# Reordering the gaps of the state loops and the entry of the second layer in a fused two-layer kernel

## The chip, the cores and the metric

One core of a Trainium2 chip runs the whole kernel in one launch. The metric is the time of an execution in microseconds (us) on the device; the times below are three runs of the kernel before the change, and one more execution was profiled. TensorE multiplies matrices, VectorE (DVE) and GpSimd (POOL) work element by element, ScalarE (ACT) evaluates functions, SyncE (SP) issues transfers.

## What is computed

Two layers over x of 4 batches, 1,024 tokens and 128 features, each `x = x + s * silu(f)` on the layer-normalised x.

- Layer 0, s: a state-space mixer. 256 inner channels come from a projection, a causal convolution of 4 taps and a SiLU (`xc`); `dt = softplus(xc W_dt + b_dt)`; B and C are 16 columns each from `xc`. For each channel and each of 16 states `h_t = exp(dt A) h_(t-1) + dt B x` runs over the tokens, and `y = sum over states of h C`. y is normalised over the channels, scaled, a skip `xc * D` added, multiplied by `silu(z)` and projected to 128.
- Layer 0, f: a router picks one of 8 experts for each token (512 tokens at most per expert); each expert is a 128x128 matrix with a bias.
- Layer 1, s: attention of 16 heads of width 8 with rotary position on q and k. Layer 1, f: 8 experts that each choose 256 tokens by a top-k over router probabilities, found by a bisection on the bits of the threshold.

## The kernel before

Every engine's program is written out by hand, in one function for each engine, with semaphores (`S(name)`) for every dependence; an engine does its instructions strictly in that order, and a wait holds all that stands behind it.

**State loop** (`units`, once for each batch b). A unit n is one state of one half of the channels, 32 in a batch, on tiles of 128x1024. GpSimd makes `dt*x*B` (`state_in`, L501) into a ring of four buffers, ScalarE `exp(dt*A)` into PSUM (`decay`, L705), VectorE runs the scan (L1137) and multiplies by C (`times_c`, L1144), for which TensorE spreads C over the partitions with a one-hot product (`spread_c`, L1682); in each fourth unit TensorE turns h (L1698) and ScalarE multiplies (L857). TensorE adds the states up in PSUM (L1716, L1707).

**Gap between two batches.** Behind unit 31, while y of batch b is finished, the next batch's dt, B and C are made. VectorE adds the conv taps (L1124), centres y (`centre`, L1216), makes dt for each channel half (`rounded_exp` L1182, `step_sizes` L1188 to L1193, `first_dtx` L1199), scales y (`scale_y`, L1224), adds the skip (L1234) and multiplies by z (L1240, both in `mix`). C is kept as three bf16 parts (`first_parts`, `second_parts` L1204, `other_parts` L758, `third_parts` L1210). ScalarE evaluates the conv SiLU (`conv_out`, L718), z's SiLU (`z_silu`), gates (`out_gates`, L842), the squares of y (`y_squares`, L811), softplus from Abs, Exp, Ln and Relu (L723 to L739) and `y_scale`. TensorE does the products by W_dt (`dt_first`, `dt_half`), W_x (`bc_proj`, L1675), the mean and variance of y (L1756, L1764) and `out_proj` (L1776), which ScalarE copies out (`keep_s`, L827). The order of ScalarE in the gap ends:

```python
                logs_and_exps()
                y_squares(b, 0)
                y_squares(b, 1)
                if more:
                    step_parts(b + 1)
                    keep_s(b)
```

**Experts of layer 0**, in the first gap (b = 0), behind all of the above: TensorE turns the gathered tokens (`turn_slots`), ScalarE copies them into `slot_T` (`keep_slots`, L836), TensorE multiplies (`expert`, L1797), VectorE adds the bias (`slot_outs`, L1247). `slot_T` and the bias `b_e0` lie in z's buffer, so both wait for the end of `mix`; SP loads the bias there (L381) and then stores the outputs.

**Entry of layer 1**, behind the fourth loop: VectorE normalises the new x (`normalise`, L1099; batch 0 ahead of `scale_y`, 1 to 3 behind `mix`), TensorE turns it (`turn1`, L1610) and does `logits1` (L1897) and q's and k's projections (`project`, L1824). GpSimd turns q (`front(0, 0)`, L572 to L596) and then adds v's bias (`values`, L601); VectorE turns k (L1354 to L1365), does the router (L1107 to L1115), ten bisection steps (L1382 to L1394, with TensorE) and then takes maxima of scores (L1477). SP stores and reloads the parts of q and k meanwhile.

## Time and profile before

| | us |
|---|---|
| three runs | 1741.87, 1739.86, 1742.65; median 1741.87 |
| the profiled execution, its own time | 1742.24 |
| its span, first to last instruction | 1740.4 |
| state loops and gaps: first scan, last scan begin | 72.8, 612.5 |
| VectorE busy in the span | 1369.0 (79%) |
| TensorE busy in the span | 1401.5 (81%) |

All starts are microseconds from the start of the span. The profile gives busy time and, for each instruction, how long its engine stood idle before it and who released it; a group "x8" is eight instructions in a row. The gaps are where VectorE runs no scan: from about 177 to 228.8, 333 to 373, 476 to 517 and, at the end, from 618 to the first maxima at 699.4.

### The profile page before, as it was taken

Reading aid. Unit: us, or ns where it says so; the run is one execution under the profiler, and the core shown is the slowest. Engines: PE = TensorE matmul, PEld = TensorE weight load, DVE = VectorE, ACT = ScalarE, POOL = GpSimd, SP = SyncE. Lnnn points to the kernel's source line nnn. Section 1 sums busy time; section 2 is a strip of 40 time slices with the busy share of each in tenths; the row PEclk is TensorE's granted clock in tenths of the full one; section 3 lists DMA queues with packets and bytes.
Section 4 is the critical chain, followed back from the end, with each engine's and each line's share of the span. In section 5 each row is a group of like instructions: output and inputs, shape, how many; then the busy total and the mean of one; then the engine's idle time right before and its main releaser. Section 6 shows DMA issues by size and latency. Waiting matters only on the chain.

```text
span 1740.4 us, 21211 instructions
## 1 busy us (share of the span) xinstructions
PE 1401.5 (81%) x7736; PEld 581.0 (33%) x7736; DVE 1369.0 (79%) x2233; ACT 1004.5 (58%) x1255; POOL 697.6 (40%) x425
## 2 busy tenths in 40 slices
PE   4778778957958865668898888888999989899866
PEld 2534444434434434222222232322333232333211
DVE  7599789889979988997888866878777878778611
ACT  4355655665576551005766757666656766566786
POOL 0399359858529822003412235322255322221220
PEclk9699889989989996558989989999999999999988
DMA  8353455244225414000312113121213211210120
GB/s 250 113 171 137 127 179 177 76 138 169 86 73 171 145 40 146 1 20 2 104 32 40 15 22 100 29 44 32 44 13 98 50 25 32 43 32 9 20 62 24
DMA packets 76259, 134.54 MB, mean 77 GB/s; under 512 B 10806, under 2 KB 44598, under 8 KB 76054
## 3 DMA queue, kind: packets, MB, share of 16 engines
q1 hardware_dynamic: 61564, 116.41, 21.5%
q0 software_dynamic: 14592, 16.79, 5.3%
q8 instruction: 61, 1.00, 0.3%
q14 instruction: 42, 0.34, 0.1%
HBM read 107.35 MB, written 32.11 MB: 80 GB/s over the span
## 4 chain that ended last, share of the span: by engine, by line
PE 37%; DVE 29%; issue 14%; ACT 13%; POOL 5%; DMA 2%; SPq 0%; POOLq 0%; DVEq 0%; ACTq 0%
DVE top L1477 11%; PE ps L1994 10%; PE ps L1972 6%; ACT big L978 6%; DVE h_ring L1137 5%; PE ps L1982 4%; POOL h_ring L501 4%; PE ps L2043 4%; PE ps L2053 3%; DVE hc_ring L1144 3%; PE ps L1824 2%; DVE places L1457 2%; PE ps L1716 1%; PE ps L1707 1%; ACT hc_ring L857 1%
## 5 line engine op out<-in xcount | busy, mean ns | idle before, releaser
L1477 DVE TENSOR_REDUCE top<-ps 128x1 f32<-128x512 f32 x1024 | 646.2, 683 | 189.0 <-PE ps L1972 185.6
L978 ACT ACTIVATE big<-ps 128x1024 f32<-128x1024 f32 x512 | 493.6, 1027 | 321.9 <-PE ps L1982 320.2
L501 POOL TENSOR_TENSOR h_ring<-dtx,b_ring 128x1024 f32<-128x1024 f32 x128 | 305.1, 2400 | 199.4 <-DVE dt_ L1190 88.0
L1972 PE MATMUL ps<-k_op,q_op 48*128 48x512 bf16 x1024 | 279.0, 413 | 79.9 <-DVE top L1477 73.2
L1137 DVE TENSOR_TENSOR_SCAN h_ring<-ps,h_ring 128x1024 f32<-128x1024 f32 x128 | 289.4, 2278 | 13.6 <-ACT ps L705 6.9
L1994 PE MATMUL ps<-big,v_grp 128*32 128x512 f32 x2048 | 289.5, 639 | 4.7 <-ACT o_T L986 4.0
L636 POOL DMA_INDIRECT acc_dram<-y_out,row x64 | 100.7, 1574 | 421.8 <-DVE y_out L1523 381.9
L1982 PE MATMUL ps<-q_op,k_op 51*128 51x512 bf16 x1024 | 206.5, 402 | 53.9 <-ACT big L978 38.6
L1972 PEld LDWEIGHTS ps<-k_op,q_op 48*128 48x128 bf16 x1024 | 66.2, 94 | 395.9 <-DVE top L1477 324.9
L705 ACT ACTIVATE ps<-dt_,a_neg 128x1024 f32<-128x1024 f32 x128 | 143.1, 1128 | 94.5 <-DVE h_ring L1137 92.1
L1716 PE MATMUL ps<-hc_ring,ident 128*128 128x512 f32 x384 | 185.8, 608 | 0.0
L1144 DVE TENSOR_TENSOR hc_ring<-h_ring,ps 128x1024 f32<-128x1024 f32 x96 | 114.8, 1195 | 5.3 <-PE ps L1682 5.3
L1982 PEld LDWEIGHTS ps<-q_op,k_op 51*128 51x128 bf16 x1024 | 50.9, 96 | 161.2 <-ACT big L978 119.0
L1682 PE MATMUL ps<-bc,pick 96*128 96x512 bf16 x192 | 58.5, 386 | 45.1 <-DVE hc_ring L1144 24.5
L1716 PEld LDWEIGHTS ps<-hc_ring,ident 128*128 128x128 f32 x384 | 72.2, 196 | 60.6 <-issue 49.8
L572 POOL TENSOR_TENSOR rot<-rot,cos 128x1024 f32<-128x1024 f32 x6 | 14.1, 2353 | 191.0 <-ACT rot L963 191.0
L624 POOL DMA_INDIRECT x_rows<-xn_dram,row x64 | 66.8, 1043 | 50.3 <-DVE row L1467 31.5
L857 ACT ACTIVATE hc_ring<-ps,c_cols 128x128 f32<-128x128 f32 x256 | 69.6, 384 | 17.2 <-PE ps L1698 17.2
L1698 PE MATMUL ps<-ident,h_ring 128*128 128x128 f32 x256 | 38.5, 298 | 46.7 <-DVE hc_ring L1144 46.7
L2053 PE MATMUL ps<-w,hid 128*128 128x128 f32 x512 | 73.9, 292 | 0.0
L1994 PEld LDWEIGHTS ps<-big,v_grp 128*32 128x32 f32 x2048 | 41.9, 110 | 94.8 <-issue 85.1
L2053 PEld LDWEIGHTS ps<-w,hid 128*128 128x128 f32 x512 | 63.6, 197 | 17.5 <-issue 11.8
(238 smaller groups left out, 1638.0 us busy)
## 6 DMA issues: line engine op xcount, KB each, us to landing
b_ring<-b_dram SPq DMA_DIRECT2D x128, 512.0 KB, 3.9
q_op<-ops_dram SPq DMA_DIRECT2D x32, 192.0 KB, 3.6
k_op<-ops_dram SPq DMA_DIRECT2D x32, 192.0 KB, 4.5
ops_dram<-qk_parts SPq DMA_DIRECT2D x7, 768.0 KB, 3.6
w<-in_w POOLq DMA_DIRECT2D x16, 256.0 KB, 3.8
ops_dram<-qk_parts SPq DMA_DIRECT2D x7, 512.0 KB, 4.5
x_all<-in_x SPq DMA_DIRECT2D x4, 512.0 KB, 6.6
xn_all<-slots_dram SPq DMA_DIRECT2D x4, 512.0 KB, 6.1
```

Of the source, the lines that this page charges most:

```text
L501: nc.gpsimd.tensor_tensor(h_sb[i], dtx[:, h], b_sb[i], ALU.mult).then_inc(S("bx_ready"), 1)
L636: gp.indirect_dma_start(out=acc_dram, out_offset=bass.IndirectOffsetOnAxis(ap=row[:, 2 * e + blk, b:b + 1].bitcast(U32), axis=0), in_=y_ou ...
L705: A(banks(2 * (n % 2), 2), dt_[:, h], ACT.Exp, scale=a_neg[:, s:s + 1]).then_inc(S("decay_ready"), 1)
L978: A(big[r % 2][:, 2 * pair:2 * pair + 2].rearrange("p j c -> p (j c)"), banks(bank, 2), ACT.Exp, scale=HD ** -0.5).then_inc(S("exp_done"), 1)
L1137: V.tensor_tensor_scan(h_sb[i], banks(2 * (n % 2), 2), h_sb[i], 0.0, ALU.mult, ALU.add).then_inc(S("scanned"), 1)
L1144: V.tensor_tensor(hc_sb[n % 2], h_sb[n % 4], banks(4, 2), ALU.mult).then_inc(S("hc_ready"), 1)
L1477: V.tensor_reduce(top2[:, c, h * NBLK + k:h * NBLK + k + 1], b_, AX_X, ALU.max).then_inc(S("top_done"), 1)
L1716: m = M(ps[:, 6 + c, :], ident[:], hc_sb[n % 2][:, cols[c]], start=(s == 0), stop=(s == NS - 1), skip_group_check=True)
L1972: M(bank("top_done", n + 1), q_op[r, o, k * P:(k + 1) * P], k_op[r, o, cols[c]], start=True, stop=True).then_inc(S("s_ps"), 1)
L1982: m = M(ps[:, bk + j, :], k_op[rr, o, k * P:(k + 1) * P], q_op[rr, o, cols[c]], start=True, stop=True)
L1994: m = M(ps[32 * j:32 * j + 32, 3, :], v_grp[G % 2][:, k, j, :], big[r % 2][:, j, :], start=(k == 0), stop=(k == NBLK - 1), skip_group_chec ...
L2053: m = M(ps[:, down_bank[0], j * P:(j + 1) * P], hid[:, q, j * P:(j + 1) * P], w2[u // 2 % 2][:, q, :], start=(q == 0), stop=(q == 3))
```

## The change

- ScalarE, in a gap: the conv SiLU of the first half and half of z's SiLU go ahead of y's second half; the squares of y go from in front of `step_parts` into it, behind the first half's softplus; `y_scale` goes to its end; rows 64 to 128 of C's parts are copied by one instruction (parts now at rows 0, 64, 96 of 128). `keep_s(b)` goes into the next loop, between its second and third decay.
- TensorE: the first input projection of the next batch one unit earlier; in the gap `dt_first` of one half ahead of the mean, the rest interleaved; the experts ahead of `out_proj`, and the first `spread_c` of the next batch ahead of `out_proj` too.
- VectorE: `second_parts` and the second half's step sizes ahead of `scale_y`; `third_parts` ahead of `mix`; two of the expert sums ahead of `mix`, six behind.
- GpSimd: the first product of a batch waits until the skip sum of `mix` is done.
- Experts: `slot_T` lies in `hc_ring`, `b_e0` has its own buffer and is loaded with the parameters at the start.
- Entry of layer 1: 1/std by Ln and Exp on ScalarE in place of Sqrt and a reciprocal; batches 0 to 2 normalised ahead of `scale_y`; k projected ahead of `out_proj` and turned before the last x is made; q projected behind `out_proj`; the last batch normalised behind the first part of k.

The diff, cut to its core:

```diff
@@ buffers and loads
-PARTS = 96
+PARTS = 128
+PART_ROWS = (0, 64, 96)
-        slot_T = [zs[:, 0, i * HALF:(i + 1) * HALF] for i in range(2)]
-        b_e0 = zs[:, 1].rearrange("p (e d) -> p e d", e=E)
+        slot_T = [hc_ring[:, 0, i * HALF:(i + 1) * HALF] for i in range(2)]
...
-            (w_out[:], t["w_out"]), (w_e0[:], t["w_e0"]), (wg1[:], t["wg1"]),
+            (w_out[:], t["w_out"]), (w_e0[:], t["w_e0"]),
+            (b_e0[:].rearrange("p e d -> p (e d)"), t["b_e0"].partition_broadcast(P)), (wg1[:], t["wg1"]),
...
-                    sp.wait_ge(S("mix_ready"), 2)
-                    sp.dma_start(b_e0.rearrange("p e d -> p (e d)"), t["b_e0"].partition_broadcast(P)).then_inc(S("b_e0_loaded"), 16)
@@ gpsimd, state_in
-                    pool.wait_ge(S("dt_step"), 6 * b + 5)
-                    pool.wait_ge(S("yvar_ps"), 2 * b)
+                    if b:
+                        pool.wait_ge(S("yvar_ps"), 2 * b)
+                        pool.wait_ge(S("yd_ready"), 2 * b)
+                    else:
+                        pool.wait_ge(S("dt_step"), 5)
@@ gpsimd, front
-                pool.wait_ge(S("qk_ready"), 4 * b + 2 * i + 2)
+                pool.wait_ge(S("qk_ready"), 4 * b + 2 * i + 2 if b else 4)
@@ scalar
-                A(bc[32:64, :], rest[32:64, :], ACT.Copy)
-                A(bc[64:96, :], rest[64:96, :], ACT.Copy).then_inc(S("b_rows_ready"), 1)
+                A(bc[64:, :], rest[64:, :], ACT.Copy).then_inc(S("b_rows_ready"), 1)
...
                 dt_relu(b, 0)
-                if b == 1:
-                    y_scale(b - 1)
+                y_squares(b - 1, 0)
+                y_squares(b - 1, 1)
                 keep_b_rows(b)
                 first_parts(b)
-                if b > 1:
-                    y_scale(b - 1)
...
                 dt_relu(b, 1)
+                y_scale(b - 1)
                 other_parts(b)
...
                     if n == 1:
+                        if b:
+                            keep_s(b - 1)
                         keep_c_cols(b)
...
-                A(std[:, part], mv[:, part, 1], ACT.Sqrt, bias=eps_col[:]).then_inc(S("std_ready"), 1)
+                A(std[:, part], mv[:, part, 1], ACT.Ln, bias=eps_col[:]).then_inc(S("std_ready"), 1)
+                act.wait_ge(S("std_ready"), n)
+                A(rstd[:, part], std[:, part], ACT.Exp, scale=-0.5).then_inc(S("rstd_ready"), 1)
...
                 table(ACT.Silu)
+                if more:
+                    conv_out(b + 1, 0)
+                    z_silu(b, 0)
                 keep_second_y(b)
                 if more:
-                    conv_out(b + 1, 0)
-                z_silu(b, 0)
+                    conv_out(b + 1, 1)
+                else:
+                    z_silu(b, 0)
                 z_silu(b, 1)
-                if more:
-                    conv_out(b + 1, 1)
                 for g in ((), (0,), (1, 2), (3,))[b]:
                     out_gates(g)
-                if not more:
-                    std1(slice(0, 3 * NBLK), 3)
                 logs_and_exps()
-                y_squares(b, 0)
-                y_squares(b, 1)
                 if more:
                     step_parts(b + 1)
-                    keep_s(b)
                 else:
+                    rstd1(slice(0, 3 * NBLK), 3)
+                    y_squares(b, 0)
+                    y_squares(b, 1)
                     y_scale(b)
...
             keep_xnT(0)
+            keep_qk(0, 2)
+            keep_qk(0, 3)
             keep_qk(0, 0)
             keep_qk(0, 1)
-            A(rsum[:, 0, 0:1], eps_col[:], ACT.Sqrt)
             keep_xnT(1)
-            std1(slice(3 * NBLK, None), 4)
-            keep_qk(0, 2)
-            keep_qk(0, 3)
+            rstd1(slice(3 * NBLK, None), 4)
@@ vector
                 if not more:
-                    inverses([0, 1, 2], 3)
-                    normalise(0, xn1[0])
+                    dve.wait_ge(S("rstd_ready"), 3)
+                    for early in range(B - 1):
+                        normalise(early, xn1[early])
                 if more:
                     rounded_exp(b + 1, 0)
                     step_sizes(b + 1, 0)
                     first_dtx(b + 1)
-                scale_y(b)
-                mix(b)
-                if more:
                     second_parts(b + 1)
                     rounded_exp(b + 1, 1)
                     step_sizes(b + 1, 1)
+                scale_y(b)
+                if more:
                     third_parts(b + 1)
                 if b == 0:
-                    slot_outs()
-            normalise(1, xn1[1])
+                    slot_outs(range(2))
+                mix(b)
+                if b == 0:
+                    slot_outs(range(2, E))
+
+            dve.wait_ge(S("qk_ready"), 2)
+            dve.wait_ge(S("w1_loaded"), N_LOADS1)
...
             last_x()
             dve.wait_ge(S("x1_ready"), B + 1)
             stats(B - 1)
             variances([B - 1], 2 * B)
-            normalise(2, xn1[2])
-            inverses([B - 1], 4)
+            dve.wait_ge(S("vector_step"), 14)
+            V.tensor_scalar(k_parts[:, 0], rot_k[0], 1.0, None, ALU.mult).then_inc(S("vector_step"), 1)
+            dve.wait_ge(S("rstd_ready"), 4)
             normalise(B - 1, xn1[B - 1])
...
@@ tensor
-                    if last and b < B - 1:
+                    if n == UNITS0 - 3 and b < B - 1:
                         x_proj(b + 1, 0)
...
+            first_spread(0)
             for b in range(B):
                 units(b)
                 more = b < B - 1
-                y_mean(b)
                 if more:
-                    dt_first(b + 1)
+                    dt_first(b + 1, 0)
+                y_mean(b, 0)
+                if more:
                     dt_half(b + 1, 0)
-                if b == 0:
-                    y_var(b)
+                y_mean(b, 1)
                 if more:
                     bc_proj(b + 1)
-                if b:
-                    y_var(b)
-                if more:
+                    dt_first(b + 1, 1)
                     dt_half(b + 1, 1)
-                if not more:
-                    turn1(0)
-                    pe.wait_ge(S("xnT_ready"), B + 1)
-                    pe.wait_ge(S("sq_ready"), 4 * B)
-                    project(0, 0)
-                    project(0, 1)
-                out_proj(b)
+                y_var(b)
                 if b == 0:
                     turn_slots(0)
...
+                if more:
+                    first_spread(b + 1)
+                else:
+                    turn1(0)
+                    pe.wait_ge(S("xnT_ready"), B + 1)
+                    pe.wait_ge(S("sq_ready"), 4 * B)
+                    project(0, 2)
+                    project(0, 3)
+                out_proj(b)
...
+            project(0, 0)
+            project(0, 1)
             turn1(1)
             pe.wait_ge(S("yn_ready"), 2 * B + 2)
             logits1(0)
-            project(0, 2)
-            project(0, 3)
```

## Rows read from the trace of the kernel before

**Rows 1.** The profile page: shares of the final chain; one group (busy us, mean ns).
```profile
PE 37%; DVE 29%; issue 14%; ACT 13%; POOL 5%; DMA 2%; SPq 0%; POOLq 0%; DVEq 0%; ACTq 0%
...
L501 POOL TENSOR_TENSOR h_ring<-dtx,b_ring 128x1024 f32<-128x1024 f32 x128 | 305.1, 2400 | 199.4 <-DVE dt_ L1190 88.0
```

**Rows 2.** Windows: busy us of each engine, then granted TensorE clock (1.00 is 2.4 GHz).
```profile
341.00:353.00 12.00, 12.00 (x29) 5.10 (x28) 4.89 (x6) 11.85 (x18) 7.12 (x7) 1.00 0.17 44
...
657.00:666.00 9.00, 8.96 (x29) 6.87 (x30) 8.89 (x37) 1.46 (x3) 0.00 (x0) 0.50 0.36 103
```

**Rows 3.** VectorE in order of time, second gap (start, us, what, idle before).
```profile
332.28 1.28 DVE L1124 SCALAR_TENSOR_TENSOR xc<-ps,chan,xc 128x1023 f32<-128x1023 f32 x1 [2.94 <-ACT xc L713]
...
349.89 0.69 DVE L1182 TENSOR_SCALAR hc_ring<-b_ring 128x1024 f32<-128x1024 f32 x1 [6.61 <-ACT b_ring L730]
...
358.25 2.73 DVE L1234 SCALAR_TENSOR_TENSOR y<-y,chan,skip 128x512 f32<-128x512 f32 x4
...
367.53 1.22 DVE L1193 TENSOR_TENSOR dt_<-dt_,relu 128x1024 f32<-128x1024 f32 x1
368.79 3.25 DVE L1210 TENSOR_TENSOR bc<-rest,bc 32x1024 bf16<-32x1024 f32 x1
372.95 4.47 DVE L1137 TENSOR_TENSOR_SCAN h_ring<-ps,h_ring 128x1024 f32<-128x1024 f32 x2 [0.91 <-ACT ps L705]
...
384.13 1.22 DVE L1144 TENSOR_TENSOR hc_ring<-h_ring,ps 128x1024 f32<-128x1024 f32 x1 [1.22 <-PE ps L1682]
```

**Rows 4.** ScalarE in order of time, second gap.
```profile
342.02 2.43 ACT L842 ACTIVATE xn_all<-xn_all,g_tok 128x128 f32<-128x128 f32 x8
344.47 1.28 ACT L688 ACT_TABLE_LOAD   x1
345.77 2.00 ACT L811 ACTIVATE h_ring<-y 128x1024 f32<-128x1024 f32 x2
```

**Rows 5.** TensorE in order of time, second gap.
```profile
346.17 3.60 PE L1675 MATMUL ps<-xc,w_x 128*96 128x512 f32 x8
...
364.43 6.28 PE L1776 MATMUL ps<-w_out,y 128*128 128x128 f32 x32 [9.52 <-DVE rest L1204]
```

**Rows 6.** ScalarE, then VectorE in order of time, first gap.
```profile
185.05 1.06 ACT L718 ACTIVATE xc<-xc 128x1024 f32<-128x1024 f32 x1 [0.37 <-DVE xc L1124]
...
218.61 1.29 DVE L1247 TENSOR_TENSOR xn_all<-ps,zs 128x512 f32<-128x512 f32 x2 [3.86 <-DMA zs<-in_b_e]
...
225.93 0.69 DVE L1247 TENSOR_TENSOR xn_all<-ps,zs 128x512 f32<-128x512 f32 x1 [0.64 <-PE ps L1797]
...
228.84 4.47 DVE L1137 TENSOR_TENSOR_SCAN h_ring<-ps,h_ring 128x1024 f32<-128x1024 f32 x2 [1.27 <-ACT ps L705]
```

**Rows 7.** VectorE, GpSimd, TensorE in order of time, last gap and entry of layer 1.
```profile
635.84 2.36 DVE L1224 TENSOR_TENSOR y<-y,yrstd 128x1024 f32<-128x1024 f32 x2 [6.37 <-ACT yrstd L820]
...
643.03 13.95 DVE L1099 TENSOR_SCALAR xn_all<-x_all,mv,rstd 128x128 f32<-128x128 f32 x8
...
661.65 2.11 DVE L1099 TENSOR_SCALAR xn_all<-x_all,mv,rstd 128x128 f32<-128x128 f32 x8
...
667.50 0.91 DVE L1345 MEMSET v_grp<- 128x1024 f32 x1 [0.16 <-issue]
...
678.77 0.41 DVE L1107 TENSOR_REDUCE m<-ps 128x32 f32<-128x256 f32 x1
...
642.29 3.04 POOL L572 TENSOR_TENSOR att<-att,cos 128x1024 f32<-128x1024 f32 x1 [32.71 <-ACT attT L963]
...
642.03 3.84 PE L1776 MATMUL ps<-w_out,y 128*128 128x128 f32 x32 [1.04 <-DVE y L1240]
657.04 1.97 PE L1610 MATMUL ps<-ident,xn_all 128*128 128x128 f32 x8 [11.16 <-DVE xn_all L1099]
658.80 3.42 PE L1897 MATMUL ps<-wg,xnT_all 128*128 128x8 f32 x16
```

**Rows 8.** VectorE in order of time, ahead of the first state loop.
```profile
56.90 0.42 DVE L1107 TENSOR_REDUCE m<-ps 128x32 f32<-128x256 f32 x1 [11.37 <-PE ps L1624]
```

More of the change, by code:

```diff
@@ L1240, in mix, with slot_outs @@
                     V.tensor_tensor(y[:, :, cols[c]], y[:, :, cols[c]], zs[:, :, cols[c]], ALU.mult).then_inc(S("mix_ready"), 1)
-            def slot_outs():
-                dve.wait_ge(S("b_e0_loaded"), 16)
-                for e in range(E):
+            def slot_outs(es):
+                for e in es:
                     dve.wait_ge(S("slot_out_ps"), e + 1)
@@ L1328, in _ @@
                     step_sizes(b + 1, 1)
+                scale_y(b)
+                if more:
                     third_parts(b + 1)
                 if b == 0:
-                    slot_outs()
-            normalise(1, xn1[1])
+                    slot_outs(range(2))
[4 more added lines that the diff above has]
+            dve.wait_ge(S("w1_loaded"), N_LOADS1)
+            V.tensor_tensor(rot_k[0], rot_k[0], cos[:], ALU.mult)
+            V.tensor_tensor(rot_k[1], rot_k[1], sin[:], ALU.mult).then_inc(S("vector_step"), 1)
+            dve.wait_ge(S("vector_step"), 13)
+            V.tensor_tensor(rot_k[0], rot_k[0], rot_k[1], ALU.add).then_inc(S("vector_step"), 1)
             last_x()
@@ L1647, in z_proj, with dt_first @@
                 i.then_inc(S("z_ps"), 1)
-            def dt_first(b):
+            def dt_first(b, h):
                 pe.wait_ge(S("xc_ready"), 2 * b + 1)
-                for h in range(NH2):
-                    pe.wait_ge(S("conv_done"), 3 * (2 * b + h + 1))
-                    for c in range(2):
-                        M(ps[:, 2 * h + c, :], w_dt[:, 0, h * P:(h + 1) * P], xc[:, 0, cols[c]],
-                          start=True, stop=False, skip_group_check=True)
+                pe.wait_ge(S("conv_done"), 3 * (2 * b + h + 1))
+                for c in range(2):
+                    M(ps[:, 2 * h + c, :], w_dt[:, 0, h * P:(h + 1) * P], xc[:, 0, cols[c]],
+                      start=True, stop=False, skip_group_check=True)
             def dt_half(b, h):
@@ L1747, in units, with first_spread, y_mean @@
                         sum_states(n0 + n)
-            def y_mean(b):
+            def first_spread(b):
+                pe.wait_ge(S("parts_ready"), b + 1)
+                if b:
+                    pe.wait_ge(S("sq_ready"), 4 * b)
+                else:
+                    pe.wait_ge(S("slot_row_ready"), 1)
+                spread_c(UNITS0 * b)
+            def y_mean(b, c):
                 pe.wait_ge(S("y0_ready"), b + 1)
                 pe.wait_ge(S("hc_ready"), UNITS0 * (b + 1) + 4)
-                for c in range(2):
-                    pe.wait_ge(S("y_ready"), 2 * b + c + 1)
-                    for k in range(NH2):
-                        i = M(ps[:, 4 + c, :], mean_w[:], y[:, k, cols[c]], start=(k == 0), stop=(k == NH2 - 1))
-                    i.then_inc(S("ymean_ps"), 1)
+                pe.wait_ge(S("y_ready"), 2 * b + c + 1)
+                for k in range(NH2):
+                    i = M(ps[:, 4 + c, :], mean_w[:], y[:, k, cols[c]], start=(k == 0), stop=(k == NH2 - 1))
+                i.then_inc(S("ymean_ps"), 1)
             def y_var(b):
@@ L1847, in _ @@
             x_proj(0, 1)
-            dt_first(0)
+            dt_first(0, 0)
+            dt_first(0, 1)
             dt_half(0, 0)
@@ L2142, in host_constants @@
     for s in range(NS):
-        for g in range(3):
-            pick[32 * g + NS + s, s, :] = 1.0
+        for row in PART_ROWS:
+            pick[row + NS + s, s, :] = 1.0
     unused = B * T + np.arange(B * NBLK)[None, :] * P + i[:, None]
```

44 lines of the change are left out of this document (18 added, 26 removed).

## The prediction

> **What bounds the kernel now.** I read the chain that ended last first: no engine owns it [rows 1]. In the stretch changed here it runs through the four state loops, the gaps between them and the entry of layer 1. Inside the loops VectorE is full, so a gap's price is VectorE's time from its last product to its next scan. Then VectorE's order of time in the second gap [rows 3]: it stands 2.94 us ahead of the first tap and 6.61 us until ScalarE's exp arrives (349.89), then works almost without a break until the scan at 372.95. ScalarE's order there [rows 4] shows why the exp is late: gate SiLUs 2.43, a table load 1.28 and squares 2.00 stand ahead of it. TensorE is full at granted clock 1.00 from 341 to 353 [rows 2], then idle 9.52 us until the output product [rows 5]. The first gap is longer: the expert sums begin at 218.61, after a 3.86 us wait for their bias load, and the scan at 228.84 comes behind the last of eight [rows 6]. In the entry of layer 1 a batch's eight normalises (2.11 us alone) take 13.95 us, exactly while GpSimd turns q; TensorE stands until 657.04 and then runs at clock 0.50 [rows 2, 7].
>
> **Second and third gap.** *Input projection one unit earlier.* It lets the first tap follow at once; of the 2.94 us some 0.4 is given back, since the projection now stands ahead of one pick product on TensorE. The second conv half and its SiLU end 2.4 us earlier, at about 339.6 in place of 342.0 (the gates' start [rows 4]). *Exps ahead of squares.* From the gates' start to the exp's end took 349.89 - 342.02 = 7.87 us. The squares' 2.00 go, half of z's SiLU (1.0, as one of the two squares) comes in: 6.9, so the exp ends at 346.5, 3.4 us earlier [rows 3, 4]. The squares are only moved. From here ScalarE is the bound: Ln, Relu, two squares, two row copies, Abs, Exp and Ln of the second half are nine passes of about 1.0, so the second Ln ends at 355.5. VectorE then does three step additions (1.22 each), the scaling 2.36 [rows 7], the third part 1.2 and the skip sum 2.73: 365.5 [rows 3]. The old order had the second step sizes last; now y's chain is last.
>
> *The added wait of GpSimd.* Its first product now waits until the skip sum is done; behind it are the next products, the second dt·x and the row gathers, and the first scan waits for it. It thus meets the two last mix products, which read two SBUF tensors. The trace shows that case: after one such VectorE instruction GpSimd wins, and the next VectorE instruction stands. The third part took 3.25 behind the addition at 367.53, which took 1.22 [rows 3]; q's first multiplication took 3.04 in place of 2.4 behind the last mix product, whose successor, a normalise, then stood [rows 1, 7]. So: product 1.2, one GpSimd product 2.4 [rows 1], product 1.2: scan at 370.3 instead of 372.95, **2.7 us** gained. Between no hold and this lie 2.4 us; I take the hold.
>
> *At the loop's entry.* The output product goes behind the first pick product, and ScalarE's copy of it stands between the second and third decay; behind that wait are c's columns, every later decay and the turned unit. With 6.28 us for the product [rows 5] the third scan waits some 0.5 us; against that, the 1.22 us wait at 384.13 [rows 3] goes, since the turn now starts earlier against the scans. Net +0.6: 3.3 for the second gap, and as much for the third, whose longer gate step stands in both orders: **6.6**. The one copy of rows 64 to 128 in place of two saves 1.0 of ScalarE and is in the chain above. Operands of 128 rows in place of 96 stream the same columns: nothing.
>
> **First gap.** No gates here, so TensorE binds behind the conv SiLU, which ended at 186.1 [rows 6] and now at 183.7. Twelve products remain on it (dt second half, second mean, b and c, dt twice, at 0.9 each: 3.60 for four [rows 5]): 194.6. Abs, Exp, Ln 3.1; step additions 3.7, scaling 2.4, third part 1.2, two expert sums 1.4, skip sum 2.7, product 1.2, GpSimd 2.4, product 1.2: 213.9. Six experts are left: sums of two 1.4, then four rounds of 1.33 (the spacing ahead of 225.93 [rows 6]): the scan at 220.6 instead of 228.84, **8.2 us**. The first experts hide behind the step work of ScalarE and VectorE. The bias load moves to the start, one more 512 KB transfer in SP's queue, where VectorE idles 11.37 us on the router's logits before it needs any of these loads [rows 8]: nothing; without that cover, at most the 3.86 seen here. SP also loses a wait that held back the next b loads.
>
> **Entry of layer 1.** Two table loads become one, so the squares start 1.0 us earlier: 1.28 [rows 4] less one more Exp of few columns, which I put at 0.3 (between nothing and a full pass of 1.0). In the trace the next instruction starts 0.02 us behind the load [rows 4]. The Trainium skill (ScalarE: Activation LUTs, What ACT_TABLE_LOAD costs) counts a drain as well, 2.66 us for a switch; by that the sum below would be 1.4 larger, and this trace does not agree. The two normalises moved ahead (4.2 us) lie in VectorE's 6.37 us idle ahead of the scaling [rows 7]: free; uncovered they would cost those 4.2. The mix ends at 642.0. k's cos, sin and sum take 3.7 more; last_x, stats and aggregates 4.7 (656.98 to 661.65 before): 650.4. But q is projected behind the output product: 641.0 + 3.84 [rows 7] + four products 3.6 + one copy 1.1 + 0.3, so GpSimd starts at 649.9 in place of 642.29. It works 13.7 (642.29 to 656.7, less the 0.7 it stood), then v's bias 2.4: 666.0. Now the **last** batch's normalise collides: first part of k and eight normalises, one per GpSimd instruction, end at 666.6. k's three other parts (3.7 at most) and the memsets (two of 0.91 [rows 7] and five small, 2.6) end at 672.9. TensorE, idle since v, is again at 0.50: turn 1.97 and two logits of 3.42 [rows 7] give 675.5. The router begins there, not at 678.77: **3.2 us**. Bounds: no collision, about 17; each normalise also holding GpSimd, 2.1 less. I take the row, which is this very collision. q's parts come 7.6 us later; ten bisection steps hide that from the operand loads, or it would cost as much.
>
> **The sum.** 8.2 + 6.6 + 3.2 = 18.0. Everything behind the router shifts with it: bisection, then VectorE's maxima. From the profiled 1742.24 that is 1724.2; that run lies 0.37 over the median of 1741.87, so **1723.9**. 3.5 us (0.2%) is what a measurement of this kernel can tell from no change.
>
> **Rivals.** *(a) Slower: TensorE's clock halves in the step chain.* Place: the mean, b/c, dt and variance products, now cut by more waits. At 0.50 twelve products of 0.9 add 10.8 us; the variance ended 2.4 us before ScalarE was free for its Ln, so y's chain ends 8.4 later in each of three gaps: 25.2 - 18.0 = +7.2, 1749. It decides once more than 6 us a gap is added. Against it: 12.00 of 12 us busy at 1.00 there [rows 2], and by my times the new order leaves no hole of over 1 us. 0.04. *(b) Gains given back at loop entry and by the port.* If the output product runs wholly at the lower clock (7.7, twice the 3.84), the third scan waits 1.5 more in two gaps and 2.3 in the first; if the entry of layer 1 also gives nothing: 18.0 - 5.3 - 3.2 = 9.5, 1732. For it: clock 0.50 behind a long idle [rows 2]. 0.20. *(c) More at the entry of layer 1.* If TensorE is still at 2.4 GHz when the last normalise comes, the logits halve and VectorE's 672.9 binds: 2.6 more; if the mix product is not held by GpSimd, 2.4 more in the first gap: 1719. If the collision goes, 1710. Against both: rows 3 and 7. 0.14. *(d) It does not do what it says*: VectorE finds other late work in every gap and less than 3.5 us is left: 1741. 0.02.
>
> **Numbers.** The forecast, 1720 to 1728, has 0.60. The range 1713 to 1733 takes in (b), the near part of (c) and the bounds of the unknown waits. Faster by over 0.2%: forecast, (b) and (c), 0.94; within: (d), 0.02; slower: (a), 0.04.
>
> **What would show it.** Right: no 2.94 ahead of the tap; two expert sums ahead of the mix, six behind, no bias load in the gap; the second mix product some 3.5 us long behind GpSimd's start; eight normalises of the last batch stretched over GpSimd's turn of q. Wrong: a clock under 0.9 between the dt halves; VectorE waiting over 2 us for the third decay; the router at or after 678.8 behind k's parts; the first maxima waiting for operand loads.

## The result and the profile after

The changed kernel takes 1722.11 us in the median (1721.73 to 1722.47), the kernel before 1741.87; the ratio is 0.9892 (95% interval 0.988 to 0.9904). The forecast was 1723.9, with 1720 to 1728 as its likely part. The profiled executions span 1720.7 and 1740.4 us, 19.7 less, where the working summed to 18.0. A table by stretches says more than the total. Each stretch runs from a mark that VectorE shows in both traces to the next; the forecast is the term of the working that falls there.

| stretch | before | after | difference | forecast |
|---|---|---|---|---|
| start to the first scan | 72.83 | 73.47 | +0.64 | 0 |
| first loop and first gap, scan to scan | 156.01 | 147.04 | -8.97 | -8.2 |
| entry of the second loop, to its seventh scan | 19.32 | 18.50 | -0.82 | 0 |
| rest of that loop and second gap | 124.79 | 122.15 | -2.64 | -2.7 |
| entry of the third loop | 18.95 | 18.41 | -0.54 | -0.6 |
| rest of that loop and third gap | 125.30 | 123.51 | -1.79 | -2.7 |
| entry of the fourth loop | 18.52 | 18.50 | -0.02 | -0.6 |
| from there to the router of layer 1 | 143.05 | 140.33 | -2.72 | -3.2 |
| router to the first maxima | 20.55 | 20.57 | +0.02 | 0 |
| first maxima to the end | 1041.08 | 1038.22 | -2.86 | 0 |

The +0.64 of the first line is not the change's: kernels with the same code up to there put the first scan anywhere from 71.8 to 73.6 us.

**Second gap, VectorE in order of time** (start, length, what, and in brackets the idle time before it and what ended it), to be held against [rows 3]:
```profile
320.87 1.28 DVE L1130 SCALAR_TENSOR_TENSOR xc<-ps,chan,xc 128x1023 f32<-128x1023 f32 x1
...
337.52 0.69 DVE L1188 TENSOR_SCALAR hc_ring<-b_ring 128x1024 f32<-128x1024 f32 x1 [1.75 <-ACT b_ring L735]
...
353.85 2.74 DVE L1240 SCALAR_TENSOR_TENSOR y<-y,chan,skip 128x512 f32<-128x512 f32 x4
356.50 2.35 DVE L1246 TENSOR_TENSOR y<-y,zs 128x1024 f32<-128x1024 f32 x2
361.16 4.60 DVE L1143 TENSOR_TENSOR_SCAN h_ring<-ps,h_ring 128x1024 f32<-128x1024 f32 x2 [2.30 <-POOL h_ring L504]
...
367.34 4.47 DVE L1143 TENSOR_TENSOR_SCAN h_ring<-ps,h_ring 128x1024 f32<-128x1024 f32 x2 [0.47 <-ACT ps L710]
```
The 2.94 us ahead of the tap are gone, and the wait for the exp is 1.75 in place of 6.61. The last lines hold a surprise: the two mix products take 2.35 us together, nothing holds them, and it is the scan that waits 2.30 for GpSimd. GpSimd's own rows say why, first its instructions of that stretch in a group (least, median and greatest length in ns), then in order of time:
```profile
L504 POOL TENSOR_TENSOR h_ring<-dtx,b_ring x6: 2344/2355/4292, 356.8 to 370.6; 128x1024 f32<-128x1024 f32 x6
...
356.76 13.54 POOL L504 TENSOR_TENSOR h_ring<-dtx,b_ring 128x1024 f32<-128x1024 f32 x5 [15.79 <-DVE y L1240]
```
One of the six took 4.29 us where the others take 2.35: the first, issued 0.26 us behind the first mix product, stood until both were through. The Trainium skill (SBUF — State Buffer, SBUF: two separate sides) says of a VectorE instruction with two SBUF inputs and a GpSimd one that reads SBUF that whichever starts first gets the ports they share for the whole instruction, and "the other fully blocks". The two rows agree: the mix products kept their lengths and GpSimd stood. Here it stood through two VectorE instructions in a row; what decides that is not shown.

**First gap, VectorE in order of time**, against [rows 6]:
```profile
205.90 0.69 DVE L1252 TENSOR_TENSOR xn_all<-ps,b_e 128x512 f32<-128x512 f32 x1
207.37 0.69 DVE L1252 TENSOR_TENSOR xn_all<-ps,b_e 128x512 f32<-128x512 f32 x1 [0.78 <-PE ps L1806]
207.98 2.73 DVE L1240 SCALAR_TENSOR_TENSOR y<-y,chan,skip 128x512 f32<-128x512 f32 x4
210.62 2.35 DVE L1246 TENSOR_TENSOR y<-y,zs 128x1024 f32<-128x1024 f32 x2
212.89 1.28 DVE L1252 TENSOR_TENSOR xn_all<-ps,b_e 128x512 f32<-128x512 f32 x2
...
219.90 0.69 DVE L1252 TENSOR_TENSOR xn_all<-ps,b_e 128x512 f32<-128x512 f32 x1 [0.26 <-PE ps L1806]
220.51 4.46 DVE L1143 TENSOR_TENSOR_SCAN h_ring<-ps,h_ring 128x1024 f32<-128x1024 f32 x2
```
Two expert sums ahead of the mix, six behind, no load among them, and the scan directly behind the last sum. Here nothing holds the scan but the experts. GpSimd's first product stood behind both mix products in this gap too (4.31 us from 210.88), but it was through 5.3 us ahead of the scan.

**Entry of layer 1: VectorE, then TensorE in order of time**, against [rows 7]:
```profile
639.28 13.94 DVE L1105 TENSOR_SCALAR s<-x_all,mv,rstd 128x128 f32<-128x128 f32 x8
...
661.91 0.42 DVE L1113 TENSOR_REDUCE m<-ps 128x32 f32<-128x256 f32 x1 [2.96 <-PE ps L1909]
...
614.07 6.34 PE L1773 MATMUL ps<-h_ring,mean_w 128*128 128x512 f32 x8 [3.77 <-ACT h_ring L814]
...
653.28 1.97 PE L1616 MATMUL ps<-ident,s 128*128 128x128 f32 x8 [9.43 <-DVE s L1105]
655.04 6.83 PE L1909 MATMUL ps<-wg,xnT_all 128*128 128x8 f32 x32
```
The forecast collision is there: eight normalises of the last batch in 13.94 us, about one to each of GpSimd's instructions (636.46 to 652.88), then the turn of 1.97 and the logits of 6.83 at a granted clock of 0.50, and VectorE waiting 2.96 for them. The last row of TensorE ahead of it, 6.34 us for the variance products, is not in the working; it comes back below.

### The profile page after: what moved, and what is told of

It reads as the page before. It is cut to its first block, busy times and chain, and to the rows that moved or that the text cites. A ratio compares the mean times of both kernels' runs of the same rounds, so it can differ in the third digit from the quotient of the medians.

```text
span 1720.7 us, 21211 instructions
## 1 busy us (share of the span) xinstructions
PE 1401.7 (81%) x7736; PEld 584.8 (34%) x7736; DVE 1363.1 (79%) x2231; ACT 996.0 (58%) x1249; POOL 695.6 (40%) x425
## 4 chain that ended last, share of the span: by engine, by line
PE 39%; DVE 31%; issue 13%; ACT 13%; POOL 3%; DMA 1%; SPq 0%; DVEq 0%; POOLq 0%; ACTq 0%
DVE top L1483 11%; PE ps L2006 10%; PE ps L1984 6%; ACT big L985 6%; DVE h_ring L1143 6%; PE ps L1994 4%; PE ps L2055 4%; DVE hc_ring L1150 3%; PE ps L2065 3%; POOL h_ring L504 3%; PE ps L1721 2%; DVE places L1463 2%; PE ps L1833 1%; PE ps L1712 1%; DVE xc L1130 1%
## 5 line engine op out<-in xcount | busy, mean ns | idle before, releaser
L1687 PE MATMUL ps<-bc,pick 128*128 128x512 bf16 x192 | 59.6, 393 | 59.8 <-DVE hc_ring L1150 24.7
L2065 PEld LDWEIGHTS ps<-w,hid 128*128 128x128 f32 x512 | 63.6, 198 | 17.5 <-issue 11.8
```

Of the source, the lines that this page charges most:

```text
L2065: m = M(ps[:, down_bank[0], j * P:(j + 1) * P], hid[:, q, j * P:(j + 1) * P], w2[u // 2 % 2][:, q, :], start=(q == 0), stop=(q == 3))
```

## The experiments

All are the changed kernel with one edit. The table gives the stretches of their profiled executions (from a loop's first scan over the gap to the next loop's first scan, so that a column holds a loop with its entry and the gap behind it; from the fourth loop's first scan to the router; from the router to the first maxima; from the first maxima to the end), how far behind the first maxima TensorE's granted clock rises from 0.50 to 1.00, and the median of the timed runs.

| kernel | first | second | third | to router | to maxima | to the end | rise | median |
|---|---|---|---|---|---|---|---|---|
| before | 156.01 | 144.11 | 144.25 | 161.57 | 20.55 | 1041.08 | 93.5 | 1741.87 |
| changed | 147.04 | 140.65 | 141.92 | 158.83 | 20.57 | 1038.22 | 90.5 | 1722.11 |
| e1 projection late | 149.66 | 142.91 | 143.53 | 156.82 | 20.58 | 1040.16 | 92.7 | 1727.85 |
| e2 squares first | 149.29 | 141.44 | 142.91 | 156.43 | 20.58 | 1041.20 | 92.6 | 1724.85 |
| e3 old entry | 147.22 | 140.67 | 141.96 | 162.40 | 20.56 | 1037.84 | 90.4 | 1726.35 |
| e4 q after k | 147.09 | 140.70 | 141.92 | 145.15 | 27.20 | 1038.22 | 90.7 | 1713.60 |
| e4b q after normalise | 146.94 | 140.67 | 141.91 | 146.59 | 25.01 | 1040.00 | 91.5 | 1715.05 |
| e5 first product early | 148.55 | 140.31 | 143.23 | 159.53 | 20.58 | 1040.45 | 93.0 | 1725.00 |
| e6 delay | 147.27 | 140.71 | 142.02 | 160.14 | 22.81 | 1040.32 | 91.7 | 1726.07 |
| e7 experts behind | 147.87 | 140.67 | 142.04 | 157.23 | 20.56 | 1040.50 | 93.1 | 1722.52 |
| e8 q on VectorE | 147.36 | 140.63 | 141.98 | 149.51 | 20.49 | 1040.61 | 93.2 | 1715.58 |
| e9 and first product | 147.12 | 139.62 | 141.79 | 148.87 | 20.50 | 1040.04 | 91.5 | 1712.06 |
| e10 bias load in the gap | 151.54 | 140.67 | 142.02 | 157.13 | 20.57 | 1040.29 | 93.0 | 1726.24 |

Stretches that an edit does not touch repeat within 0.5 us in the gaps, but not behind them; read across a row by stretch, and don't judge an edit by its median alone.

**e1: the input projection one unit later again.**
```diff
-                    if n == UNITS0 - 3 and b < B - 1:
+                    if last and b < B - 1:
                         x_proj(b + 1, 0)
```


> The changed kernel with one part undone: the first input projection of the next batch is issued again one unit later. Theory (the working of the prediction): VectorE waits again ahead of the first tap, some 2.9 us, and everything behind it in a gap is 2.4 us later, so each of the three gaps is 2.4 us longer and the whole 7.2 us: 1729.3 against 1722.1. Rival: ScalarE, TensorE or the expert chain sets the end of a gap, not the tap; then VectorE waits ahead of the tap but less behind it, and the sum is under 3 us.

The three stretches are 2.62, 2.26 and 1.61 longer, 6.5 together for 7.2 expected, and VectorE stands 2.93 us ahead of the tap again; the rival falls. The third number is made of two: the gap is 2.27 longer and the entry of its loop 0.66 shorter, so the gaps alone give 7.15. The median is 5.7 above the changed kernel's. Behind the gaps the end became 1.9 longer and the way from the fourth loop's first scan to the router 2.0 shorter (0.76 of it in that loop's entry), without an edit there.

**e2: squares ahead of the exps again.**
```diff
             def step_parts(b):
+                y_squares(b - 1, 0)
+                y_squares(b - 1, 1)
                 dt_abs(b, 0)
...
                 dt_relu(b, 0)
-                y_squares(b - 1, 0)
-                y_squares(b - 1, 1)
```


> The changed kernel with the two squares put back ahead of the step's Abs, Exp and Ln on ScalarE. Theory: the exp is 2.0 us later plus a wait for the centring, up to 0.5, but the nine ScalarE passes behind the first Abs become seven and the second Ln ends where it did before, so in the second and third gap only the order changes: 0 to 1.0 a gap. In the first gap, where TensorE binds, nothing. Total 0 to +2. Rival (exps ahead of squares is what brought the gain): 2.0 a gap later in the second and third gap, total +4 to +6.

0.79 and 0.99 in the second and third gap, as expected: with ScalarE the bound, the order counts for little. But 2.25 in the first, where nothing was expected. ScalarE's rows there, then VectorE's:
```profile
186.82 1.06 ACT L814 ACTIVATE h_ring<-y 128x1024 f32<-128x1024 f32 x1
189.68 1.06 ACT L814 ACTIVATE h_ring<-y 128x1024 f32<-128x1024 f32 x1 [1.80 <-DVE y L1222]
190.64 1.10 ACT L728 ACTIVATE dt_<-ps,chan 128x1024 f32<-128x1024 f32 x1
...
192.86 0.69 DVE L1188 TENSOR_SCALAR hc_ring<-b_ring 128x1024 f32<-128x1024 f32 x1 [3.21 <-ACT b_ring L735]
...
200.79 1.23 DVE L1194 TENSOR_TENSOR dt_<-dt_,hc_ring 128x1024 f32<-128x1024 f32 x1
...
212.76 2.35 DVE L1246 TENSOR_TENSOR y<-y,zs 128x1024 f32<-128x1024 f32 x2
```
The same two steps of VectorE in the changed kernel:
```profile
189.47 0.69 DVE L1188 TENSOR_SCALAR hc_ring<-b_ring 128x1024 f32<-128x1024 f32 x1
...
198.60 1.23 DVE L1194 TENSOR_TENSOR dt_<-dt_,hc_ring 128x1024 f32<-128x1024 f32 x1 [0.47 <-ACT dt_ L740]
```
The second square waits 1.80 us for the centring, and the exp behind it comes late: VectorE, which had no wait for it, now stands 3.21 us. The 1.10 and 0.47 us that it stood ahead of the second half's steps take up a part of that; those steps start 2.2 later and the mix products 2.1 later (212.76 in place of 210.62; the first scans of the two traces lie within 0.1 us). The sums behind the mix add the rest.

**e7: all eight expert sums behind the mix; e10: besides, their biases loaded in the gap.**
```diff
-                if b == 0:
-                    slot_outs(range(2))
                 mix(b)
                 if b == 0:
-                    slot_outs(range(2, E))
+                    slot_outs(range(E))
```
and for e10, besides, with the load at the start taken out, in SP's queue and in front of the sums:
```diff
+                    sp.wait_ge(S("mix_ready"), 2)
+                    sp.dma_start(b_e0[:].rearrange("p e d -> p (e d)"), t["b_e0"].partition_broadcast(P)).then_inc(S("b_e0_loaded"), 16)
...
+                dve.wait_ge(S("b_e0_loaded"), 16)
```


> The changed kernel with all eight expert sums behind the mix, in place of two ahead of it and six behind. Theory: the mix ends 1.5 to 2.2 us earlier, but TensorE's experts 2 and 3 start only when sums 0 and 1 are done, so one more pair of rounds of 1.3 to 1.7 us stands in the gap: the first gap 1 to 2 us longer (148 to 149 in place of 147.0), nothing elsewhere. Rival (the gain of the first gap is the bias load alone, 3.9 us, and the earlier steps): the first gap is as long as now.

> The kernel with all eight expert sums behind the mix, and besides the load of the experts' biases put back into the first gap, behind the first mix. Theory: VectorE waits again some 3.9 us for the load behind the mix, TensorE's experts 2 to 7 start only then, and the first gap gets 3 to 4 us longer than with the sums alone behind (151 to 152 in place of 147.9); the start of the kernel is the same within 0.7. Rival (the load was not what held the sums, or it is hidden behind TensorE's experts): under 1 us longer.

The split of the sums is worth 0.83 (147.87 - 147.04), under the 1 to 2 expected; the load 3.67 (151.54 - 147.87), as expected, with VectorE standing 3.69 for it. The four parts undone here sum to 2.62 + 2.25 + 0.83 + 3.67 = 9.4 in the first gap, against 8.97 measured. The new order of TensorE's products and the earlier conv SiLU were not undone by themselves, so the sum doesn't show that these four are all.

**e3: the old entry of layer 1** (one early normalise, the square root's own table, q first on GpSimd, k last on VectorE; the edit is the diff's part behind the last loop, taken back).

> The changed kernel with the entry of layer 1 as it was: two table loads, one early normalise, q turned first on GpSimd, k last on VectorE. Theory: the router is 2.7 us later (from the fourth loop's first scan to the router 161.6 as in the kernel before, not 158.8), and the loop of layer 1, from the first maxima to the last, takes 953.5 or 956.5 us by where TensorE's clock rises in it: 1724.8 or 1727.8 in all. Rival (the shorter loop of layer 1 comes from the new entry, for example from q and k arriving in another order): the loop takes 956.5 whatever the clock does, 1727.8.

The router is 3.57 later (162.40 - 158.83), near the 3.2 of the working and more than the 2.7 expected here. The rest takes 1037.84, the short one of the two times, with the old entry: the rival falls.

**e4 and e4b: GpSimd turns q only behind k's parts, or behind the last normalise.**
```diff
                 pool.wait_ge(S("qk_ready"), 4 * b + 2 * i + 2 if b else 4)
+                if b == 0:
+                    pool.wait_ge(S("k_parts_ready"), 1)
```
(e4b waits for `xn_ready`, 2 * B.)

> The changed kernel with one wait added: GpSimd starts to turn q only when VectorE has made k's three parts. Theory (GpSimd's products hold VectorE's normalise of the last batch): the eight normalises take 2.1 in place of 13.94 us, k's first part 0.7 in place of 2.19, the last transpose starts near 643.9 when v is projected, the two last logits end near 651 at the latest, the router begins near 651 in place of 661.9; q's parts are 6 to 7 us later, still ahead of the first maxima: 10 us faster, 1712, less or more by up to 3 for where the clock rises. Rival 1 (the normalises are slow for another reason, such as waiting for statistics): no change of the normalises. Rival 2: the first maxima now wait for q's operands, and half of the gain is lost: 1717.

> The changed kernel with one wait added: GpSimd starts to turn q when the eight normalises of the last batch are done, three instructions ahead of the end of k's parts. Theory (the same exclusion): GpSimd starts some 3 us earlier than with the wait for k's parts, k's three other parts are held by up to three GpSimd products (3.1 become 7 to 9.5 us) and the first step of the bisection, which was held for 6.6 us there, by 2 to 3 us less; the router is at 651 to 653 instead of 647, the first maxima at the same time within 1.5: 1713 to 1715. Rival: it is faster by the 3 us that GpSimd ends earlier, 1710.

VectorE of e4 in order of time:
```profile
636.70 2.14 DVE L1107 TENSOR_SCALAR s<-x_all,mv,rstd 128x128 f32<-128x128 f32 x8
...
647.08 0.42 DVE L1115 TENSOR_REDUCE m<-ps 128x32 f32<-128x256 f32 x1 [2.51 <-PE ps L1911]
...
649.29 1.30 DVE L1123 TENSOR_TENSOR probs<-ex,r 128x256 f32<-128x256 f32 x1
650.63 1.99 DVE L1390 TENSOR_TENSOR cand<-thr,bit 128x32 int32<-128x32 int32 x1
...
656.10 2.22 DVE L1390 TENSOR_TENSOR cand<-thr,bit 128x32 int32<-128x32 int32 x1
658.35 0.42 DVE L1392 TENSOR_TENSOR over_thr<-probs,cand 128x256 bf16<-128x256 f32 x1
659.26 0.19 DVE L1398 SCALAR_TENSOR_TENSOR step<-ps,bit 128x32 int32<-128x32 f32 x1 [0.49 <-PE ps L1930]
659.49 0.18 DVE L1401 TENSOR_SCALAR bit<-bit 128x32 int32<-128x32 int32 x1
659.80 0.19 DVE L1390 TENSOR_TENSOR cand<-thr,bit 128x32 int32<-128x32 int32 x1
```
Eight normalises take 2.14 in place of 13.94, and the router is 13.7 earlier: the collision was the cause. But GpSimd's 16 us (642.13 to 658.26) then meet the bisection. Its step of 32 columns, 0.19 us as the last row shows, takes 1.99 and 2.22, and 6.6 us of the gain go back ahead of the first maxima (27.20 for 20.57). Neither rival was right: the maxima did not wait for q's operands. The router's maximum, which reads PSUM, took its usual 0.42 in the middle of a GpSimd product (646.87 to 649.21). With e4b the two effects trade against each other, though by less than expected: the router comes 1.44 later than in e4 where 4 to 6 were expected, and the first maxima behind it 2.2 sooner; together 171.6 against 172.35 for e4 and 179.4 for the changed kernel.

**e5: only the first product of a batch ahead of the skip sum.**
```diff
                     if b:
                         pool.wait_ge(S("yvar_ps"), 2 * b)
-                        pool.wait_ge(S("yd_ready"), 2 * b)
                     else:
                         pool.wait_ge(S("dt_step"), 5)
+                if n % UNITS0 == 1 and b:
+                    pool.wait_ge(S("yd_ready"), 2 * b)
```


> The changed kernel in which only GpSimd's first product of a batch no longer waits for the skip sum (it waits for the step sizes and the variance, as soon as its buffer is free); the second waits for the skip sum instead. Theory (a VectorE instruction with two SBUF inputs and a GpSimd product exclude each other, so the 2.35 us of the two mix products and the 2.4 us of the product stand one behind the other): the product now falls beside the second half's step sizes, where VectorE has 1.0 us of idle time; there it costs 0.8 to 1.5, and the scan no longer waits 2.30 us for GpSimd: 0.8 to 1.5 us shorter in the second and third gap, the first gap unchanged within 1: 2 to 3 us faster, 1719.5, if the clock rises as before. Rival (VectorE does not stand for it at all): 2.3 shorter in each, 4.6 in all. Rival 2 (the product takes its whole length from VectorE's chain): 0.

The second stretch is 0.34 shorter, the third 1.31 and the first 1.51 longer, 2.5 together where even the second rival had 0: my place for the product was wrong. GpSimd, then VectorE in the second gap and behind it:
```profile
348.28 3.07 POOL L505 TENSOR_TENSOR h_ring<-dtx,b_ring 128x1024 f32<-128x1024 f32 x1 [7.20 <-DMA b_ring<-b_dram]
...
349.18 3.25 DVE L1200 TENSOR_TENSOR dt_<-dt_,relu 128x1024 f32<-128x1024 f32 x1
...
360.91 4.69 DVE L1144 TENSOR_TENSOR_SCAN h_ring<-ps,h_ring 128x1024 f32<-128x1024 f32 x2
...
368.86 4.47 DVE L1144 TENSOR_TENSOR_SCAN h_ring<-ps,h_ring 128x1024 f32<-128x1024 f32 x2 [2.15 <-ACT ps L711]
```
The product waited 7.20 us more, for b's rows, and so missed VectorE's idle time and fell into a stretch where VectorE is full: the third step addition takes 3.25 in place of 1.23. The scan no longer waits for GpSimd, and comes only 0.34 sooner. In the first gap the product falls beside the scaling, which takes 4.51 in place of 2.35. The third gap itself is 0.34 shorter, too; what is lost there is the entry of the third loop, 1.66 longer, where the third scan waits 2.15 for its decay in place of 0.47.

**e6: 2.2 us more on VectorE ahead of the bisection.**
```diff
             router(1, probs[:].rearrange("p b k e -> p (b k) e"))
+            for j in range(2):
+                V.tensor_reduce(prest[:, 0, 0, j:j + 1], cos[:], AX_X, ALU.max)
```


> The changed kernel with two more reductions on VectorE behind the router's probabilities, about 1.2 us each, whose result nobody reads: everything from the bisection on begins 2.5 us later, nothing else is changed. Theory (from the first maxima on the time depends on where TensorE's granted clock rises to 1.00 in the work): from the first maxima to the end it takes 1038.2 us when the clock rises 90.5 us behind them and 1041.1 when it rises 93 us behind them, and something between or below for other distances; so the whole gets longer by anything from 0 to 6 us, and that distance tells which. Rival (that stretch is the same whatever the clock does): 2.5 us longer, 1038.2 from the first maxima to the end, whatever the distance.

The delay itself is 2.24 us, and from the first maxima to the end 2.1 more are lost (1040.32), with the clock's rise at 91.7; the rival falls.

**e8: q turned on VectorE; e9: besides, the first product of the third and fourth loop on VectorE.**
```diff
-            front(0, 0)
...
+            V.tensor_tensor(rot_q[0], rot_q[0], cos[:], ALU.mult)
+            V.tensor_tensor(rot_q[1], rot_q[1], sin[:], ALU.mult).then_inc(S("q_step"), 1)
...
+            V.tensor_tensor(qk_parts[:, 2], rot_q[1], qk_parts[:, 1], ALU.subtract).then_inc(S("rows_ready"), 1)
...
+                if more and b:
...
+                    V.tensor_tensor(h_sb[n0 % 4], dtx[:, 0], b_sb[n0 % 4], ALU.mult).then_inc(S("bx_ready"), 1)
```


> The changed kernel in which VectorE turns q and makes its three parts itself, behind k's parts and ahead of the router, and GpSimd writes the four fills of v's groups; GpSimd keeps v's bias. Theory (GpSimd's products take their whole length from VectorE, 16.4 us of them in all, while VectorE does the same seven steps of q in 7.5 us): from the fourth loop's first scan to the router some 148 us, from there to the first maxima 20.6 to 23, together 168 to 171 in place of 172.4 with the wait for k's parts and 179.4 in the changed kernel; 1709 to 1712, and 3 less or more for where the clock rises. Rival (VectorE's 7.5 us come on top, since GpSimd worked beside it): together 177 to 180, 1719 to 1721.

> The kernel with q on VectorE, and besides in the second and third gap the first product of the next batch on VectorE behind the mix (some 1.2 us), GpSimd's first product being the second one, issued behind it. Theory: the scan no longer waits 2.30 us for GpSimd, and 1.2 us of product come in: 1.1 shorter in each of these gaps, the second scan waits at most 0.3; 2 us faster than with q on VectorE alone. Rival (the product on VectorE takes 2.4 us or more, or the second scan now waits 2 us for GpSimd): nothing or slower.

e8: 149.51 + 20.49 = 170.0, inside the 168 to 171, and 9.4 less than in the changed kernel. GpSimd was freed of 14 us of work; VectorE does the seven steps from 643.00 to 652.77, 9.8 us of which 2.0 are a wait beside GpSimd's product for v's bias, and is rid of 2.2 of fills. The median, 1715.58, is above the 1709 to 1712 expected, with 2.4 us more behind the first maxima (1040.61). e9 in the second gap and behind it:
```profile
357.97 1.22 DVE L1357 TENSOR_TENSOR h_ring<-dtx,b_ring 128x1024 f32<-128x1024 f32 x1
359.30 2.29 DVE L1153 TENSOR_TENSOR_SCAN h_ring<-ps,h_ring 128x1024 f32<-128x1024 f32 x1
361.97 2.29 DVE L1153 TENSOR_TENSOR_SCAN h_ring<-ps,h_ring 128x1024 f32<-128x1024 f32 x1 [0.39 <-POOL h_ring L507]
...
366.54 4.47 DVE L1153 TENSOR_TENSOR_SCAN h_ring<-ps,h_ring 128x1024 f32<-128x1024 f32 x2 [1.17 <-ACT ps L720]
```
Against e8 the second gap is 1.01 shorter and the third 1.07, as expected; but the entry of the third loop is 0.89 longer, since its third scan now waits 1.17 for the decay, and that of the fourth 0.75 (within the 17.7 to 18.5 that it takes without an edit), so up to four fifths of it go back. The median of 1712.06 (ratio to the kernel before 0.9834, interval 0.9817 to 0.985) is the best found, clear of the changed kernel's interval. By the stretches nearly all of that is q on VectorE; the 3.5 us between the medians of e8 and e9 are more than this edit's stretches show.

## Why the forecast came out, point by point

**The first gap** (8.2 forecast, 8.97 measured). The changes that the working names each bring time, but its sum is near by luck in part. It put 2.4 us of GpSimd's hold between the two mix products here as well; the rows show none (210.62, x2 in 2.35), and the scan does not wait for GpSimd at all. With both traces counted from the first scan, the skip sum ended 1.0 later than worked out, the mix took 2.5 less without the hold, and from the mix to the scan it took 0.8 more. The working also gave the squares nothing here; e2 puts their place at 2.25, since VectorE then stands for the exp.

**Its loop entry** (0 forecast, 0.82 measured) was left out of the sum, although the same edits were counted in the later ones: a wait of 1.59 us for the pick product is gone there, and one of 0.80 for the third decay has come.

**The second gap** (2.7 and 2.64; entry 0.6 and 0.54, where 1.22 less 0.5 would have been 0.7). Projection, exps, ScalarE as the new bound, y's chain last: each is in the rows. The hold at the port has the size forecast and the wrong victim: the text said that the second mix product would take some 3.5 us behind GpSimd's start; the mix ran through and GpSimd's product took 4.29. Since the scan waits for both, the sum is the same. e5 shows that the two exclude each other and do not just follow in this order: moved elsewhere, the product takes 2.0 us from VectorE.

**The third gap** (2.7 forecast, 1.79 measured) is the step that carried a row where it didn't hold. "As much for the third" took over the 0.91 us wait for the decay that ends the second gap of the kernel before [rows 3]. VectorE of the kernel before at the end of its third gap:
```profile
513.85 3.25 DVE L1210 TENSOR_TENSOR bc<-rest,bc 32x1024 bf16<-32x1024 f32 x1
517.20 4.50 DVE L1137 TENSOR_TENSOR_SCAN h_ring<-ps,h_ring 128x1024 f32<-128x1024 f32 x2
```
The scan has no idle time in brackets ahead of it, so that there was no such wait to win. The fourth loop's entry likewise had 0.76 us of that wait in place of 1.22, kept 0.65 of it, and gave nothing.

**The entry of layer 1** (3.2 forecast, 2.72 measured between two traces, 3.57 by e3). Every sign named for it ahead of time is there, and the collision is the cause of the long normalise (e4). Not in the working: the last loop's variance products, of which a part runs at the lower clock. They took 5.19 us before and 6.34 in the changed kernel, where the granted clock is 0.57 from 612 to 620. So the 1.0 us that the squares come earlier is lost again ahead of the scaling. In e2, with the clock at 1.00 from 616 to 624, they took 3.70:
```profile
618.21 3.70 PE L1773 MATMUL ps<-h_ring,mean_w 128*128 128x512 f32 x8 [3.77 <-ACT h_ring L814]
```
and the way to the router 2.4 us less, with the same code. The length of these products sets the way: from the fourth loop's seventh scan to the router, less their time, the seven kernels with this entry (the changed one, e1, e2, e5, e6, e7, e10) take 133.98 to 134.22, while the products range from 3.70 to 6.36. The kernel before takes 137.86. So the new entry by itself gave 3.87, more than the 3.2, and 1.15 of it went to these products. What else differs in the table's column is the entry of the fourth loop: 17.7 to 18.5, but 20.13 in e5 and 19.79 in e6. In e6 its code is unchanged; VectorE waits 1.69 us for a pick product there in place of 0.65, with the clock at 0.50 from 507.3 to 514.1 in place of 510.2 to 513.6.

**"Everything behind the router shifts with it"** is a step that failed, too: 2.86 us more were won there. The granted clock of TensorE rises 93.5 us behind the first maxima in the kernel before, 90.5 in the changed one, so that 3.0 us of the same work run at half the clock in the one and not in the other. The windows of before, then of after (stretch, its length, busy time of TensorE, its weight loads, VectorE, ScalarE and GpSimd, then the granted clock and two columns on DMA):
```profile
700.00:792.00 92.00, 60.82 (x306) 18.23 (x306) 85.86 (x222) 5.71 (x6) 0.00 (x0) 0.50 0.05 10
793.00:820.00 27.00, 24.32 (x146) 6.29 (x144) 22.75 (x39) 17.91 (x19) 13.38 (x7) 1.00 0.00 1
```
```profile
683.00:773.00 90.00, 58.62 (x296) 17.97 (x296) 85.26 (x222) 3.82 (x5) 0.00 (x0) 0.50 0.05 10
773.00:803.00 30.00, 27.04 (x161) 6.96 (x159) 24.45 (x42) 20.57 (x22) 13.39 (x7) 1.00 0.00 1
```
The first rows with weight on TensorE, the attention products at 787 and 770 us, come 87.5 us behind the first maxima in both. The late rise is not the whole of it: the 129th of the 1,024 maxima is 1.30 us later in the kernel before (118.71 and 117.41 behind the first), the 225th 2.90 (203.26 and 200.36). Between the two the clock of the kernel before falls to 0.50 once more, for 3.4 us from 823.6, and that of the changed one does not. Over thirteen kernels with the same code from there on, the three that see the rise before 91 us take 1037.8 to 1038.2 to the end, the ten that see it at 91.5 or later 1040.0 to 1041.2; e3 has the early rise with the old entry, e6 the late one with the new. The ten do not lose it in one place: six have that further fall, and in the four without it (e2, e4b, e6, e9) 2.5 us are lost between the 417th and the 513th maximum, with the falls of the clock behind the rise at other places as well. So the 2.86 us are no merit of the new order, but go with the moment at which the work arrives; that the clock causes them is shown by this going together and not by an edit of the clock alone. Whether the same separates the executions of one kernel (e4: 1709.72 to 1716.17) is not shown. Without the 2.86, and without the 0.64 lost at the start, the stretches of the change give 17.5 of the 18.0 forecast. That they come so near is luck in part: the first gap and its loop entry gave 1.6 more than worked out, the third gap, the fourth loop's entry and the entry of layer 1 2.0 less.

**The rivals.** The clock between the halves of dt stayed at 1.00 (327 to 345 us), so (a) did not come. The third scan waits 0.80, 0.47 and, in the fourth loop, 0 us, so (b) did not; of (c), TensorE was at 0.50 when the last normalise came, the mix products were not held, which brought no time since the scan waited for the experts or for GpSimd itself, and the larger figure, the collision gone, is what e4, e4b and e8 make real, 7 to 9.4 us.

## What to carry to other kernels

Work that a second engine seems to do "beside" VectorE was not free here when both read SBUF: add its length to VectorE's row, then see whether VectorE would do it in half the time itself. When a reordering gives each engine its waits in another place, forecast by stretch and carry no wait from one stretch to another without its own row. And where TensorE's clock changes level near the stretch behind the edit, a gain or loss of 2 to 3 us there, as here, can belong to the moment of arrival: compare several kernels before crediting it to the edit. A total that comes out near its forecast says little by itself; here terms of up to 2.5 us stood against each other.

## What had not been expected of the hardware

A VectorE instruction of 32 columns, 0.19 us alone, takes up to 2.22 us beside GpSimd's products (e4), so here the price went by the instruction and not by its size; instructions that read PSUM kept their 0.42. GpSimd's fills, which read no SBUF, cost VectorE nothing to be seen: in e8 they ran from 631.81 to 633.9 while VectorE's third addition and the sums behind it kept their lengths. And GpSimd's first product waited for two VectorE instructions in a row in every gap (4.29 to 4.31 us), where in the entry of layer 1 the two engines took turns.
